# The second graph pass: gathering rows of h2 by edge, replaced by a dense product with a bf16 table of edge counts

**Profile.** The page is one execution under the profiler, slowest core; times in us unless marked ns, Lnnn a source line. Parts: engine busy times, 40 slices in busy tenths (PEclk is TensorE's granted clock), DMA queues, the critical chain, the costliest instruction groups (busy, mean ns, idle before and its releaser), DMA issues. The chain is left out here.

```text
span 3772.2 us, 77714 instructions
## 1 busy us (share of the span) xinstructions
PE 3278.8 (87%) x18548; PEld 2787.5 (74%) x18548; DVE 2473.6 (66%) x6708; ACT 1579.6 (42%) x3670; POOL 2396.4 (64%) x2440
## 2 busy tenths in 40 slices
PE   5899999999999999985799976777777777729997
PEld 3799999999999999973588854555555555518886
DVE  6699998888888877777322245666666666652444
ACT  6566666666666666635688842000000000023232
POOL 1356777777777777667777776777777777740000
PEclk9999999999999999996899988999999999969999
DMA  5333333333333333301000013333333333300000
GB/s 148 85 84 83 84 84 84 85 84 85 85 85 84 84 86 85 83 10 28 2 1 1 1 32 88 105 105 105 105 105 105 105 105 106 106 19 16 17 19 29
DMA packets 331444, 265.16 MB, mean 70 GB/s; under 512 B 250311, under 2 KB 280068, under 8 KB 331259
## 3 DMA queue, kind: packets, MB, share of 16 engines
q0 software_dynamic: 100816, 207.58, 19.6%
q1 hardware_dynamic: 225172, 52.63, 7.0%
q10 hardware_dynamic: 5396, 4.32, 0.4%
HBM read 241.68 MB, written 21.99 MB: 70 GB/s over the span
## 5 line engine op out<-in xcount | busy, mean ns | idle before, releaser
L594 POOL DMA_INDIRECT W<-h,erec x1564 | 1518.7, 971 | 673.8 <-issue 396.6
L1082 PE MATMUL bank<-W 128*128 128x256 f32 x3128 | 779.7, 392 | 231.5 <-DMA W<-h,erec 228.9
L1082 PEld LDWEIGHTS bank<-W 128*128 128x128 f32 x3128 | 564.2, 190 | 447.0 <-issue 353.5
L949 PE MATMUL bank<-m_sb,W 128*128 128x256 f32 x3128 | 738.1, 379 | 0.0
L949 PEld LDWEIGHTS bank<-m_sb,W 128*128 128x128 f32 x3128 | 593.5, 190 | 76.9
L599 POOL DMA_INDIRECT rec_s<-R x506 | 522.7, 1033 | 154.2 <-issue 154.2
L1656 DVE SCALAR_TENSOR_TENSOR X<-bank,rs,X 128x256 f32 x782 | 342.3, 479 | 360.2 <-PE bank L1082 359.8
L690 ACT ACTIVATE st<-st (+5 forms) x13 | 2.9, 220 | 1087.7 <-DVEq L1218 1087.6
L743 ACT ACTIVATE W<-bank 128x512 f32<-128x512 f32 x391 | 233.5, 597 | 525.2 <-PE bank L949 522.5
L960 PEld LDWEIGHTS bank<-W 128*128 128x128 f32 x3128 | 410.4, 192 | 21.6 <-DVE W L1358 1.5
L936 PE MATMUL bank<-W,m1e 101*128 101x128 f32 x3128 | 415.0, 276 | 0.0
(11 more groups left out here) (299 smaller groups left out, 3923.1 us busy)
## 6 DMA issues: line engine op xcount, KB each, us to landing
W<-h,erec POOLq DMA_INDIRECT x1564
attr<-in_edge_attr SPq DMA_DIRECT2D x390, 50.0 KB, 1.8
h<-W SPq DMA_DIRECT2D x100, 128.0 KB, 1.7
rec_s<-R POOLq DMA_INDIRECT x506, 2.1
erec<-rec_d SPq DMA_DIRECT2D x391, 3.0 KB
erec<-rec_s SPq DMA_DIRECT2D x391, 3.0 KB, 1.8
out_x<-W SPq DMA_DIRECT2D x24, 256.0 KB, 2.1
rec_s<-srec,sidx POOLq DMA_INDIRECT x294, 2.2
```

The costliest lines, as they stand in the source:

```text
L594: eng.indirect_dma_start(out=Gt[:, a % GSET, g, :], out_offset=None, in_=table[:, :], in_offset=where).then_inc(s_out[a % GSET], 16)
L949: ins = eng.matmul(bank[4 + b][:, g * H:(g + 1) * H], S1[:, b, k, g * P:(g + 1) * P], m2_sb[:, k, :], start=False, stop=(k == 1 and g == G ...
L1082: ins = eng.matmul(bank[b][:, j * H:(j + 1) * H], hot, Gt[:, a % GSET, g, :], start=(g == 0), stop=(g == GRP - 1))
```

**Starting point.**

| | us |
|---|---|
| median of the timed runs | 3772.84 |
| the profiled execution's own time | 3773.85 |
| its span | 3772.2 |
| busy: PE, DVE, POOL, ACT | 3278.8, 2473.6, 2396.4, 1579.6 |

**Reference program.**

```python
# x: 6250 x 256, src, dst: 100000 edges (dst sorted), edge_attr: 100000 x 50
x = x + L0_gnn(layernorm(x), (src, dst), edge_weight, edge_attr)   # first pass over the edges
x = x + L0_ffn(layernorm(x))                                        # top-k gated FFN
x = x + L1_gnn(layernorm(x), W, (src, dst))                         # second pass over the edges
x = x + L1_ffn(layernorm(x))                                        # two experts

def L1_gnn(x, W, edge_index):
    loops = jnp.arange(N)
    src = jnp.concatenate([edge_index[0], loops])
    dst = jnp.concatenate([edge_index[1], loops])
    deg = segment_sum(ones(src), src, N)
    vals = rsqrt(deg)[src] * rsqrt(deg)[dst]
    h = x @ W.T
    return segment_sum(vals[:, None] * h[dst], src, N)
```

**Patch.** The edges are no longer put in the order of `src`, and h2 is no longer gathered on the path that these inputs take. During the first pass ScalarE's DMA queue writes zeros over a table `count_d` of 6272 x 6272 bf16 cells in DRAM (lines of 8192 cells), 49 DMAs of 128 lines. VectorE computes a key dst * 8192 + src for each edge, compares each with its 40 neighbours on either side (`near`, 34 cuts of 23 columns) and so gets how often the pair occurs; doubles go to a spare column. GpSimd scatters the counts (2 bytes a cell, 128 edges an instruction): 301 instructions beside the first pass and 481 after it. The stage of h2 splits rs * h2 into three bf16 parts (high, middle, low) that stay in SBUF. The second pass goes through seven groups of seven blocks of `src` (one PSUM bank each); for each of 49 blocks of `dst` it loads 128 x 896 counts and runs, for each bank, one matmul of 512 columns (high and middle part) and one of 256 (low part). The two halves of a bank are added to X when the group ends. The old way remains in a branch for other inputs. The padding of the edge list gets keys of its own nodes (`edge_i`).

```diff
+SHIFT = 13
+LINE = 1 << SHIFT
+NEAR = 40
+CUT = 23
+GROUPS = tuple((7 * g, 7 * g + 7) for g in range(7))
...
-    FIRST_TURNS = TILES // BURST
-    MIDDLE_TURNS = FIRST_TURNS + TILES // 5
-    ORDER_TURNS = MIDDLE_TURNS + TILES // 2
-    MOVE_FROM, MOVE_TO = FIRST_TURNS + 1, (NT - LSET) // LSET
+    MOVE_FROM, MOVE_TO = 5, (NT - LSET) // LSET
     MOVED = MOVE_TO - MOVE_FROM
     HEAD = EARLY * (MOVED + 1)
+    CUTS = -(-E // (P * CUT))
+    SCATTERS = CUTS * CUT
+    SPAN = CUT + 2 * NEAR
+    BLOCKS = GROUPS[-1][1]
...
+    count_d = nc.dram_tensor("count_d", (NPAD, LINE), BF16, kind="Internal").ap()
+    count_cells = count_d.rearrange("d (s e) -> (d s) e", e=1)
...
             # SyncE, second pass
+                    def load_counts(g, k, u):
+                        lo, hi = GROUPS[g]
+                        j, n = u * LSET + k, BLOCKS * g + u * LSET + k
+                        wait(eng, e2["agg"], n - LSET + 1)
+                        eng.dma_start(Ab[:, (k + BLOCKS * g) % LSET, 0:(hi - lo) * P],
+                                      count_d[bass.ds(j * P, P), lo * P:hi * P]).then_inc(s_in2[(k + BLOCKS * g) % LSET], 16)
...
             # GpSimd
-            def scatter_src(place, record, s_done):
-                eng.indirect_dma_start(out=rec_s[:, :], out_offset=bass.IndirectOffsetOnAxis(ap=place, axis=0),
-                                       in_=record, in_offset=None).then_inc(s_done, 16)
+            def scatter_count(cell, many, s_done):
+                eng.indirect_dma_start(out=count_cells[:, :], out_offset=bass.IndirectOffsetOnAxis(ap=cell, axis=0),
+                                       in_=many, in_offset=None).then_inc(s_done, 16)
...
             # ScalarE, one in each turn of 8 supertiles of the first pass
+            def fill_blank(j):
+                eng.wait_ge(s_blank, j * 16)
+                eng.dma_start(count_d[bass.ds(j * P, P), 0:BLOCKS * P].rearrange("p (k n) -> p k n", k=4),
+                              blank.bitcast(BF16).unsqueeze(1).to_broadcast([P, 4, BLOCKS * P // 4])).then_inc(s_blank, 16)
...
             # ScalarE, stage of h2
+                    wait(eng, p2["rest"], t - NSET + 1)
+                    flat = lambda v: v[:, bass.ds(t, 1), :].rearrange("p a n -> p (a n)")
+                    eng.activation(flat(H3[0]), bank[4 + a][:, 0:H], ACT.Copy, scale=rs[:, bass.ds(t, 1)])
                     eng.activation(ob[:, a, :], bank[4 + a][:, 0:H], ACT.Copy,
                                    scale=rs[:, bass.ds(t, 1)]).then_inc(p2["out"], 1)
+                if "mid" in do:
+                    t, v, a = at(k, u, -5, per=NSET)
+                    eng.wait_ge(p2["rest"], t + 1)
+                    eng.activation(H3[1][:, bass.ds(t, 1), :].rearrange("p a n -> p (a n)"), rest1[:, a, :],
+                                   ACT.Copy).then_inc(p2["mid"], 1)
...
             # TensorE
             phase_end(eng, 4)
-            schedule(2)
-            eng.wait_ge(s_mq, 3)
-            eng.matmul(bank[6][:, 0:NT], vcast[:, :], from_q, start=True, stop=True)
-            eng.matmul(bank[7][:, 0:NT], vcast[:, :], to_q, start=True, stop=True).then_inc(s_sched, 1)
             node_products(p2)
...
+                    def counted(g, k, u, last=False):
+                        lo, hi = GROUPS[g]
+                        j, slot = u * LSET + k, BLOCKS * g + k
+                        a, v = slot % LSET, slot // LSET + u
+                        begin = isinstance(j, int) and j == 0
+                        eng.wait_ge(s_in2[a], v * 16 + 16)
+                        for i in range(hi - lo):
+                            if begin and g:
+                                eng.wait_ge(e2["add"], (GROUPS[g - 1][0] + i + 1) * 2)
+                            eng.matmul(bank[i][:, :].rearrange("p (k n) -> p k n", k=2), Ab[:, a, i * P:(i + 1) * P],
+                                       H2[:, :, bass.ds(j, 1), :].rearrange("p k a n -> p k (a n)"), start=begin, stop=False)
+                            ins = eng.matmul(bank[i][:, H:2 * H], Ab[:, a, i * P:(i + 1) * P],
+                                             H3[2][:, bass.ds(j, 1), :].rearrange("p a n -> p (a n)"),
+                                             start=False, stop=last)
+                        ins.then_inc(e2["agg"], 1)
...
             # VectorE, beside the first pass (in place of order_first, order_middle, order_rest)
+            def counts(j, u):
+                m, done = u - 2, (u - 2) * 16 + 2
+                own = pair[:, NEAR:NEAR + CUT]
...
+                if j == 1:
+                    eng.wait_ge(s_fill, done + 1)
+                    around = bass.AP(pair.tensor, pair.offset + 1, [pair.ap[0], [1, 2 * NEAR - 1], [1, CUT]])
+                    eng.tensor_tensor(equal, around, own.unsqueeze(1).to_broadcast([P, 2 * NEAR - 1, CUT]),
+                                      ALU.is_equal).then_inc(s_fill, 1)
...
             # VectorE, stage of h2: beside norm and finish, for each tile
+                    eng.tensor_tensor(rest1[:, a, :], ob[:, a, :], H3[0][:, bass.ds(t, 1), :].rearrange("p a n -> p (a n)"),
+                                      ALU.subtract).then_inc(p2["rest"], 1)
...
+                    eng.tensor_tensor(flat(H3[2]), rest1[:, a, :], flat(H3[1]), ALU.subtract).then_inc(s_low, 1)
...
             # VectorE, second pass
+                    for g, (lo, hi) in enumerate(GROUPS):
+                        eng.wait_ge(e2["agg"], BLOCKS * (g + 1))
+                        for i in range(hi - lo):
+                            v = X[:, lo + i, :]
+                            for half in range(2):
+                                wait(eng, e2["add"], (lo + i) * 2 + half)
+                                eng.scalar_tensor_tensor(v, bank[i][:, half * H:(half + 1) * H], rs[:, lo + i:lo + i + 1], v,
+                                                         ALU.mult, ALU.add).then_inc(e2["add"], 1)
```

More of the change, by code:

```diff
@@ L54 @@
 EARLY = 7
-BURST = 10
 NSET = 4
@@ L159, in gnn_ffn_kernel @@
         pos_src = col(10592, I32)
[L160 to L167, removed]
+        blank = R[:, 3200:3984]
+        near = R[:, 4400:4400 + CUTS * SPAN].bitcast(I32).rearrange("p (m n) -> p m n", n=SPAN)
+        many_all = R[:, 8192:8192 + SCATTERS // 2].bitcast(BF16)
+        equal = R[:, 8600:8600 + (2 * NEAR - 1) * CUT].rearrange("p (d c) -> p d c", c=CUT)
+        node_of, far_off = R[:, 10420:10420 + SPAN].bitcast(I32), R[:, 10525:10525 + CUT + NEAR]
+        cell_all = R[:, 10592:10592 + SCATTERS].bitcast(I32)
+        over, pair = R[:, 12592:12592 + CUT + NEAR], R[:, 12660:12660 + SPAN].bitcast(I32)
+        ahead_of = R[0:1, 8800:8800 + NT]
+        aside, change = (R[:, 7904 + 24 * k:7904 + 24 * k + CUT] for k in range(2))
+        sooner, later = equal[:, 0, :], equal[:, NEAR, :]
+        aside, change = aside.bitcast(I32), change.bitcast(I32)
+        edge_i = R[0:1, 7604:7604 + 2 * NEAR + SCATTERS * P - E].bitcast(I32)
+        H3 = [XT[:, k, :].bitcast(BF16)[:, 0:NPAD * 2].rearrange("p (t n) -> p t n", n=H) for k in range(2)]
+        H2 = XT[:, :, :].bitcast(BF16)[:, :, 0:NPAD * 2].rearrange("p k (t n) -> p k t n", n=H)
+        H3.append(R[:, 0:NPAD].bitcast(BF16).rearrange("p (t n) -> p t n", n=H))
+        Ab = W[:, 0:LSET * 832].bitcast(BF16).rearrange("p (a n) -> p a n", a=LSET)
+        rest1 = W[:, 4096:5120].rearrange("p (a n) -> p a n", a=NSET)
         src_lo, src_hi = col(11392), col(12192, BF16, COLS // 2)
@@ L483, in loads2 @@
             def loads2(count, narrow):
+                if narrow:
+                    def load_counts(g, k, u):
[4 more added lines that the diff above has]
+                                      count_d[bass.ds(j * P, P), lo * P:hi * P]).then_inc(s_in2[(k + BLOCKS * g) % LSET], 16)
+                    for g in range(len(GROUPS)):
+                        for k in range(LSET):
+                            load_counts(g, k, 0)
+                        with eng.Fori(1, BLOCKS // LSET) as u:
+                            for k in range(LSET):
+                                load_counts(g, k, u)
+                        for k in range(BLOCKS // LSET * LSET, BLOCKS):
+                            load_counts(g, k, 0)
+                    return
+                for v, a in ((dst_i, dst), (src_i, src)):
+                    for part in (slice(0, SPLIT), slice(SPLIT, ROWS)):
+                        eng.dma_start(v[part, :], two(a)[part, :]).then_inc(s_edges, 16)
+                eng.wait_ge(s_order, 4)
                 def load2(k, u, do):
                     q, _, a = at(k, u)
-                    wait(eng, e2["oh"], q - LSET + 1)
+                    wait(eng, e2["oh"], (q - LSET + 1) * 2)
                     wait(eng, e2["agg"], q - LSET + 1)
-                    s = q * SUP if narrow else eng.value_load(offs_i[0:1, bass.ds(q, 1)], min_val=0, max_val=E)
+                    s = eng.value_load(offs_i[0:1, bass.ds(q, 1)], min_val=0, max_val=E)
```

(172 more changed lines are left out.)

279 lines of the change are left out of this document (102 added, 177 removed).

**Estimate beforehand.** GpSimd's gathers bound the second pass before, TensorE's matmuls after; TensorE fills the first. 132 us gained there, less 12 between the passes and about 5 in the first, gave 115 less: 3657 us, between 3615 and 3730 8 times in 10.

**After the run.** Change in run time: -3.4%.

The changed kernel takes 3645.77 us (median of four runs, 3644.52 to 3650.79) where the kernel before takes 3774.68 us beside it; the ratio is 0.9661, with a 95% interval from 0.9644 to 0.9678. The profiled execution has a span of 3649.1 us, 123.1 us less than the one before.

A forecast was written before the change was run, and what follows sets the result against it.

The forecast's parts named there:

- The sum of 115 us: Whole kernel: 132 us less in the second pass, 12 us lost ahead of it, about 5 us lost in the first pass.
- The gathers of before, 988 us: Second pass before the change: 391 supertiles of two GpSimd gathers, one each 1.26 us, make 988 us.
- A block at 341 ns, 819 us: Second pass: two bf16 matmuls a block, 223 and 118 ns, 341 ns together; 49 x 49 blocks make 819 us.
- About 5 us at each change of groups: Second pass: 14 serial adds of 0.48 us hold the banks, about 5 us beyond what TensorE covers, six times.
- The second pass in all, 856 us: Second pass: 819 us of blocks, about 5 us six times, 7 us at the end: 856 us, 132 less.
- 12 us lost between the first pass and the second: Ahead of the second pass: fewer scatters, less scheduling, but a longer h2 stage, ending near 2315 us instead of 2303.
- 5 us for the first pass: First pass, full on TensorE: the filling, its last wait and the flags cost about 5 us.
- The way to be slower that was named: zeros and 2-byte scatters slow GpSimd: First pass: 0.25 us more per GpSimd instruction costs 160 us, giving 3817 us; chance of slower by over 0.2%: 0.10.

**Why the prediction was right.**

The prediction was 3657 us, faster, from 3615 to 3730 us; the kernel takes 3645.8 us in place of 3774.7. The main cause: the second pass was bound by GpSimd's gathers, one each 1.26 us (0.96 us and 0.30 us to the next), and took 989.2 us; now it is bound by the columns of TensorE's bf16 matmuls and takes 836.4 us. It runs 2401 blocks, each a matmul of 512 and one of 256 columns, at 0.325 us a block. With the third of the columns that carries the low part left out, the kernel took 3387.1 us in its one run, 258.7 us less, which is 2401 times 0.108 us. The direction and the mechanism held. That the sum of 115 us came so near the 123.1 us of the traces is partly luck: the second pass gained 21 us more than forecast and the part between the passes 28 us more, and the first pass lost 42 us more. Of the terms:

- *The gathers of before, 988 us.* Measured 989.2 us, from the first product to the last add.
- *A block at 341 ns, 819 us.* Too long by 39 us. It was estimated from f32 records of the first FFN and of the first pass, 223 and 118 ns for 512 and 256 bf16 columns; 33 blocks of the second pass lie within 10.72 us, 0.325 us each, 780 us in all. The step from f32 to bf16 held in the trace of before: 381 ns is the mean of a bf16 record of 512 columns, and 380 ns that of an f32 record of 256. But the 223 ns are 7.15 us over 32 records, with the whole length of the last one counted in; (7.15 - 0.38) / 31 gives 218 ns.

```profile
L1055 PE MATMUL bank<-R 128*128 128x256 f32 x1600 | 355.4, 380 | 0.0
```

  The Trainium skill, page "TensorE: Matmul & The Clock Gate", section "Wait — 56ns, not 53.3ns?", puts back-to-back matmuls at the full clock N / 2.4 GHz and about 2.5 ns apart, an estimate of 215.8 + 109.2 = 325 ns for this block. The trace agrees with it (0.325 us).
- *About 5 us at each change of groups,* where TensorE waits for VectorE to add the banks to X. Too short: groups begin their adds each 119.2 us ((3179.65 - 2464.70) / 6) and hold 343 blocks of 0.325 us, 111.5 us, so 7.7 us are lost. The 14 adds last 7.24 us, as was reckoned, and the waits for them cost about what was put down: at the first change TensorE took seven blocks from 2464.17 to 2471.99 us, 5.5 us more than 7 x 0.325. What was missed is the clock: while TensorE takes one block for each pair of adds, the granted clock falls to 0.50, the 1.2 GHz level, and stays there until 2475 us, some blocks beyond the last wait. The five blocks from 2471.99 to 2475.14 us took 1.5 us more than 5 x 0.325. The windows around the first change (us, busy by engine, then clock, DMA share, GB/s):

```profile
2455.00:2464.00 9.00, 9.00 (x57) 5.45 (x56) 0.00 (x0) 0.00 (x0) 0.00 (x0) 1.00 0.35 97
2464.00:2468.80 4.80, 2.14 (x11) 0.55 (x8) 3.85 (x8) 0.00 (x0) 0.00 (x0) 0.95 0.28 82
2468.80:2475.00 6.20, 5.47 (x16) 1.78 (x17) 2.92 (x7) 0.00 (x0) 0.00 (x0) 0.50 0.13 34
2475.00:2500.00 25.00, 25.00 (x155) 15.08 (x154) 0.00 (x0) 0.00 (x0) 0.00 (x0) 1.00 0.35 93
```

- *The second pass in all, 856 us.* Measured 836.4 us: the block too long, the change of groups too short. The sum of the measured parts is 780 + 6 x 7.7 + 7.2 for the last adds, and about 3 us at its begin, where the clock stood at 0.51 for 5.2 us.
- *12 us lost between the first pass and the second.* Wrong way: this part got 16.4 us shorter. The stage of h2 took 83.6 us (2262.84 to 2346.42), 1.67 us a tile where 2 were reckoned, so that it ended 3.2 us sooner after the first pass than the scatters did before. The other 13.1 us lie between that end and the first product: 17.2 us before (the last scatter ended at 2303.06, the first product began at 2320.28), 4.1 us now. This gain was not in the sum. The first loads of the second pass, before and after:

```profile
2313.75 3.98 SPq L489 DMA_DIRECT2D erec<-rec_s  x8
```

```profile
2347.74 3.86 SPq L524 DMA_DIRECT2D W<-count_d  x8
```

  From the first load to the first product it was 6.5 us, a load of records and a gather behind it; now it is 2.8 us, one load of the table. The larger part, 9.4 us, was saved ahead of the load: before, it was issued 10.7 us after the last scatter ended, now 1.3 us after the stage. What filled the 10.7 us is not shown; with six scatters a turn, where scatters ended last again, it was 4.7 us.
- *5 us for the first pass.* This is the term that failed most: the pass got 46.6 us longer. The prediction saw that GpSimd's instructions fill nine tenths of the pass, but took that as an average. In the turns of the loop (eight supertiles each) that have seven scatters they fill all of it: 16 gathers and 7 scatters took 30.3 us before, which is what TensorE needs for the eight supertiles. With the compare beside them they took 31.8 us. So any lengthening went straight into the time.
- *The way to be slower that was named: zeros and 2-byte scatters slow GpSimd.* It had the right engine, the wrong main cause and too high a price: 0.25 us more for each instruction, where the trace shows 0.067 (1.078 us in place of 1.011). What lengthened GpSimd's instructions is VectorE's compare of 128 x 1817 elements: a gather issued during its 2.05 us took 2.57 us and not 0.96. From 600 to 1240 us the instructions beside a compare took 29.4 us more than usual, 1.5 us a turn, as much as the turn grew. With the compare and its adds cut short, and all zeros written, the kernel took 3605.8 us, and the first pass ended 42.2 us earlier. With six scatters a turn in place of seven, all zeros and the whole compare, the pass ended 41.5 us earlier too (3644.6 us in all, as the scatters put off then ended last). With a seventh of the zeros alone it took 3625.7 us: they have a share, through GpSimd's instructions (1.049 us in place of 1.078), in those beside no compare, and how is open. The shares do not add up to 46.6 us, as nothing more comes back once a turn of GpSimd is as short as TensorE's 30.3 us. Some 4 to 5 us of the 46.6 remain in both runs that restore the pace; they were not tried by themselves.

The Trainium skill, page "SBUF — State Buffer", section "Who interferes with whom", states that a VectorE instruction with two SBUF inputs contends with a GpSimd instruction that reads SBUF; the page's section "Summary: rules for kernel authors" adds that the second one to issue is blocked until the first finishes. The compare has two inputs in SBUF and the gather reads its indices from there. The trace agrees: the gather was issued at 722.10 us, the compare ended at 723.85 us, and the gather ended 0.82 us later, at 724.67 us.

**What to carry to other kernels.**

When gathers by index bound a pass, a dense product with a table of counts can be faster although it does far more arithmetic, as long as TensorE takes the columns at full rate: cost it by the columns (0.325 us for 768 of bf16 here), and add the change of accumulators. An engine that is nine tenths busy on average may be full in the turns that matter; count its instructions in one turn, against what the pace-setter needs for that turn, before more work is put beside it. And look at what the new work does to the issue of GpSimd's DMAs: the compare of 2.05 us and its adds, once a turn, cost this kernel more (40.0 us came back without their length) than the 79 MB of zeros (20.1 us came back with a seventh of them).

**What the runs showed of the hardware.**

- A GpSimd gather of 128 rows that takes 0.96 us took 2.57 us when issued during a VectorE compare of 2.05 us with both inputs in SBUF; with a seventh of the zeros a scatter in its place took 2.48 us.
- From 2465.85 us on TensorE took about a block each microsecond (a matmul of 512 and one of 256 columns, then a wait of about half a microsecond). The granted clock was 1.00 from 2467 to 2468 us, 0.64 in the next microsecond and then 0.50, the 1.2 GHz level. After the last wait, released at 2471.99 us, blocks followed one another without a gap, and from 2475 to 2500 us the clock was 1.00 again.
- Scatters of 2 bytes were as fast to issue as those of 12 bytes: 1.045 us each behind the first pass, 1.033 us before.
